# Pacing the first weight loads: each of the third to eighth waits for the landing of the one two places in front

## What was changed

From the third item on (`i == 2`, v0) the issue waits for a landing: v0 for both halves of k0, q0 for k1, v1 for v0, q1 for q0, k2 for v1, q2 for q1. The ninth item and the later ones keep their own condition, but stand behind these in SyncE's program.

```diff
+AHEAD = 2
...
                         sp.dma_start(raw[0][:, part * width:(part + 1) * width], w_begin[part]).then_inc(begin_in[part], 16)
                     return
+                if i == AHEAD:
+                    sp.wait_ge(begin_in[FIRST_LOADS - 1], 16)
+                if AHEAD < i < RAW:
+                    landed = i - AHEAD
+                    sp.wait_ge(w_in[landed], loaded(landed))
                 width = chunk_width(item) * chunks_of(item)
```

## The computation

```python
h = rmsnorm(layernorm(x), ln_weight)
q, k, v = h @ w_q.T, ctx @ w_k.T, ctx @ w_v.T        # each 4096 x 512 weights
p = where(mask, softmax(where(mask, q k^T + position_bias, -inf)), 0)
x = x + layernorm(x) + (p v) @ w_out.T
g = layernorm(x)
x = x + ((silu(g @ Wg.T * ag) * (g @ Wu.T * au)) @ Wd.T) * ad
```

## Where the time went without the edit

| what | value |
|---|---|
| time, median of 3 runs | 159.07 us (158.6 to 159.19) |
| the profiled execution: time; span of its slowest core | 160.29 us; 157.3 us |
| spans of the 8 cores | 156.0 to 157.3 us |
| busy TensorE / VectorE / ScalarE | 150.6 / 126.9 / 118.3 us |
| moved by the DMA engines | 46.01 MB |
| DMA busy share, GB/s in 4 to 8 us | 0.84, 236 |
| the same in 8 to 12, 12 to 16 us | 1.03, 293; 0.95, 303 |
| the same in 16 to 20, 20 to 24, 24 to 28 us | 1.02, 330; 1.03, 350; 1.00, 338 |
| the same in 40 to 60, 60 to 80, 80 to 100 us | 1.00, 338; 1.01, 336; 1.00, 331 |
| SyncE issues k1, v0, q0, v1 at | 2.57, 3.46, 4.01, 4.79 us |
| SyncE issues q1, k2, q2 at | 6.05, 6.81, 7.51 us |
| SyncE issues v2, k3 (ninth and tenth item) at | 14.38, 18.85 us |

### Profiler output for the unedited kernel

The page is one execution under the profiler, slowest core; times in us unless marked ns, Lnnn a source line. Parts: engine busy times, 40 slices in busy tenths (PEclk is TensorE's granted clock), DMA queues, the critical chain, the costliest instruction groups (busy, mean ns, idle before and its releaser), DMA issues.

```text
span 157.3 us, 2285 instructions; the slowest of 8 cores (156.0 to 157.3 us)
## 1 busy us (share of the span) xinstructions
PE 150.6 (96%) x817; PEld 128.6 (82%) x817; DVE 126.9 (81%) x154; ACT 118.3 (75%) x214; POOL 18.6 (12%) x24
## 2 busy tenths in 40 slices
PE   6499999999999999999999999999999999999993
PEld 6399959888888888888888888898887877889872
DVE  0121047998998999996989997999997899999993
ACT  3101037999899999995899998999999849977620
POOL 1014005003300050030501100003000005100000
PEclk9999999999999999999999999999999999999999
DMA  6899999999999999999999999999999999997001
GB/s 99 238 291 296 342 336 345 325 339 343 308 365 323 354 325 340 314 319 347 363 306 315 335 323 362 344 296 350 329 346 309 304 307 316 343 222 200 14 0 67
DMA packets 8185, 46.01 MB, mean 292 GB/s; under 512 B 912, under 2 KB 1168, under 8 KB 3440
## 3 DMA queue, kind: packets, MB, share of 16 engines
q1 hardware_dynamic: 8176, 45.89, 91.1%
HBM read 45.62 MB, written 0.26 MB: 292 GB/s over the span
## 4 chain that ended last, share of the span: by engine, by line
PE 79%; DVE 8%; ACT 6%; DMA 4%; issue 1%; SPq 0%; ACTq 0%
PE bank L723 52%; PE bank L809 9%; DVE w_lo L533 5%; PE bank L894 4%; DMA raw<-in_w_begin 4%; PE bank L884 3%; PE bank L916 3%; ACT w_hi L378 2%; PE bank L784 2%; PE bank L903 2%; PE bank L845 2%; PE bank L931 1%; ACT nrm L414 1%; DVE negmax L553 1%; ACT pr L414 1%
## 5 line engine op out<-in xcount | busy, mean ns | idle before, releaser
L533 DVE TENSOR_TENSOR w_lo<-raw,w_hi 128x1024 fp32r<-128x1024 f32 (+1 forms) x68 | 81.8, 1240 | 6.9 <-ACT w_hi L378 6.7
L378 ACT ACTIVATE w_hi<-raw 128x1024 fp32r<-128x1024 f32 (+1 forms) x68 | 67.3, 1039 | 0.6 <-DMA raw<-in_wq 0.4
L723 PE MATMUL bank<-w_hi,cT_hi 128*128 128x512 f32 x56 | 22.9, 409 | 0.0
L343 POOL TENSOR_TENSOR bias<-bias,maskadd 128x512 f32<-128x512 f32 x8 | 13.3, 1664 | 80.5 <-DMA bias<-in_bias 80.5
L723 PE MATMUL bank<-w_hi,cT_lo 128*128 128x512 f32 x56 | 22.0, 392 | 0.0
L723 PE MATMUL bank<-w_hi,xT_hi 128*128 128x512 f32 (+1 forms) x52 | 20.5, 394 | 0.0
L723 PE MATMUL bank<-w_hi,xT_lo 128*128 128x512 f32 (+1 forms) x52 | 19.3, 381 | 0.0
L723 PE MATMUL bank<-w_lo,cT_hi 128*128 128x512 f32 x56 | 15.2, 391 | 0.0
L723 PE MATMUL bank<-w_hi,at_hi 128*128 128x512 f32 x36 | 14.7, 408 | 0.2 <-ACT at_hi L432 0.2
L723 PE MATMUL bank<-w_lo,xT_hi 128*128 128x512 f32 (+1 forms) x52 | 14.1, 380 | 0.0
L723 PE MATMUL bank<-w_lo,at_hi 128*128 128x512 f32 x36 | 13.8, 396 | 0.0
(11 more groups left out here) (94 smaller groups left out, 219.4 us busy)
## 6 DMA issues: line engine op xcount, KB each, us to landing
raw<-in_wv SPq DMA_DIRECT2D x8, 1024.0 KB, 21.3
raw<-in_wq SPq DMA_DIRECT2D x8, 1024.0 KB, 22.1
raw<-in_wo SPq DMA_DIRECT2D x8, 1024.0 KB, 22.3
raw<-in_wk SPq DMA_DIRECT2D x7, 1024.0 KB, 22.5
raw<-in_wgu SPq DMA_DIRECT2D x4, 1024.0 KB, 21.4
bias<-in_bias SPq DMA_DIRECT2D x8, 256.0 KB, 22.8
raw<-in_wd SPq DMA_DIRECT2D x2, 1024.0 KB, 20.6
raw<-in_wgu_last SPq DMA_DIRECT2D x2, 704.0 KB, 22.1
```

The costliest lines, as they stand in the source:

```text
L343: pool.tensor_tensor(bm[g % BIAS][:, :, :], bm[g % BIAS][:, :, :], maskadd[:, :, :].broadcast_to([P, HG, S]), ALU.add).then_inc(bm_ready, 1)
L378: act.activation(part_of(w_hi, item, piece), part_of(raw, item, piece), ACT.Copy, scale=scale)\
L533: dve.tensor_tensor(part_of(w_lo, item, piece), part_of(raw, item, piece), part_of(w_hi, item, piece), ALU.subtract).then_inc(lo_ready, 1)
L723: return pe.matmul(dst, stationary[part][0:rows, c, :], chunk_of(ring, item, c, cols), start=first, stop=last)
```

## On the chip

The edit cost 1.5% of the run time.

The changed kernel took 161.69 us as the median of 4 runs (160.94 to 162.2), against 159.08 us before (158.6 to 159.19). The ratio is 1.0154, with a 95% interval from 1.0115 to 1.0192: about 2.5 us slower. The profiled execution took 161.61 us; its slowest core, core 5, spans 159.0 us, the same core 157.0 us before.

The account below looks back on a forecast made before the run. TensorE, almost back to back from 7.60 us, was taken to bound the kernel, with k0's first half the only load on the chain. -0.2 us at the start and +0.3 leaking through gave 159.2 us, range 158.0 to 161.4.

Parts of the forecast that it names:

- an earlier first half of k0: Kernel start: the change can help only by landing this half earlier; at most a few tenths, -0.2 us in the sum.
- just covered, by 0.2 us: Paced loads: one 1 MB item still queued lasts 3.1 us, against a latency of about 2.9 us per load.
- the slowest hardly: Paced loads: DMA engines that run ahead of the others may idle, the slowest hardly; no size given.
- mostly absorbed: Loads up to q2: landings 0.5 to 1.5 us later, mostly absorbed, since v2 was copied at 38.26 us without wait.
- leaking through: Later loads: the part of their later landings that reaches the kernel's time, +0.3 us.
- The room: Later loads: spare time before use; TensorE wants v1 at 28.11 us, over 3 us after its first half copy.
- The late issue of the ninth item: v2, issued at 14.38 us before, now behind q2 at about 26 us: still early enough for a never empty queue.
- The way to the slower side: Six paced loads each lose about 1 us, buffers absorb about 3 of 6: 162 us; slower by over 0.5%: 0.33.

## Looking back

### Why the prediction was wrong

The main cause of the slower time: with at most one 1 MB item left in the queue at each issue, the core's DMA engines ran dry before the released load brought its first data. The stretch from 16 to 32 us moved at 296 GB/s on the mean of the cores and not at 333, the weights came late, and the kernel lost 2.5 us (ratio 1.0154). With the wait on the item three places in front, two left in the queue, the rate was 339 GB/s and the ratio 0.9987 (0.9959 to 1.0016); with the wait on the item directly in front, none left, the kernel took 177.08 us in the one run that can be compared.

Step by step, of a prediction that put 159.2 us in a range up to 161.4:

- It held that the change could help only by an earlier first half of k0, worth 0.2 us. The earlier start came: TensorE began on k0 at 6.51 us on the mean of the eight cores and at 6.68 before, and on k1 at 13.05 and 13.66. A gain in the time did not: in the changed kernel later loads ate it up, and with the wait three places in front, where the first loads are thinned out as well, the interval of the ratio holds 1.
- The step that failed: one item in reserve was to last 3.1 us, the latency to be 2.9 us, "just covered, by 0.2 us". Both ends were wrong in kind. The latency was taken from issue to landing of a 256 KB load at the start of the kernel, and the reserve was taken as a whole item at the moment of the landing. On core 5 of the changed kernel only 513 KB of k2 were left when q1's landing was seen, 1.4 us at 377 GB/s, and the data of the load issued at that moment came 2.3 us later. 1.4 does not cover 2.3; about 0.9 us of near emptiness followed, which is the stretch from 29.5 to 31.0 us with 229, 98 and 0 GB/s. That engines of the 16 which ran ahead might idle was said, and set aside with "the slowest hardly"; the traces don't say how much of the missing half item was such running ahead and how much was the lag of the landing behind the last byte.
- The other failed step: 0.5 to 1.5 us of later landings by q2 were to be "mostly absorbed", with 0.3 us leaking through. The lateness itself came out at 1.4 us on the mean of the cores, inside that range, but at 3.6 us on core 5 (36.41 in place of 32.81 us), and the time is that of the slowest core. And little was absorbed: on core 5 the second group's scores came 2.65 us later. TensorE did not stand waiting for v1's products, but for qT, a small copy that ScalarE makes behind v1's copy (1.57 us idle). The room was read from core 0, where ScalarE had waited 0.22 us for v1 and 0.38 us for q1, where v1's products came over 3 us after its first half copy, and where no load but the first half of k0 stood on the chain that ended last. Core 0 was the late one of the eight, its k1 products began at 15.08 us and those of the others at 13.07 to 13.96, so every load seemed early there. The other seven showed waits of 0.76 to 1.80 us for v1 and 1.13 to 2.12 us for q1 before the change, and on core 3 of the kernel before, q1's load and its copy stood on the chain (start us, length us, what):

```profile
6.11 21.78 DMA raw<-in_wq
27.91 2.01 ACT w_hi L378 x2
```

  ScalarE's timeline on core 5 of the kernel before:

```profile
22.91 2.00 ACT L378 ACTIVATE w_hi<-raw 128x1024 fp32r<-128x1024 f32 x2 [1.06 <-DMA raw<-in_wv]
...
27.55 2.01 ACT L378 ACTIVATE w_hi<-raw 128x1024 fp32r<-128x1024 f32 x2 [2.12 <-DMA raw<-in_wq]
```

  ScalarE was standing ready for these loads already, and their lateness went straight on to it: on core 5 it began both copies 1.11 us later after the change.
- The late issue of the ninth item was judged harmless. It came at 28.25 us on core 0 and 29.03 on core 5 and not at 26, and the judgement held: with only that item held back until 26.95 us, and the second to eighth issued at once, the ratio was 1.0007 (0.9968 to 1.0046).
- The way to the slower side was named: six loads losing about 1 us each, 162 us at the end. Its mechanism is the measured one. That its 162 us lie close to the measured 161.69 us is partly luck: it counted 6 us lost and 3 of them absorbed, where 1.8 us of transfer were missing on the mean of the cores in 16 to 32 us, 2.5 us on core 5, and most of it came through.

Two rules of the Trainium skill bear on it. The Trainium skill, "DMA: Bandwidth & Descriptors", section "Two DMAs through the same engine are not ordered", says that nothing orders DMAs across the 16 engines. By that rule, a landing comes when the last of them is done while others are in the next item already; the half item left at q1's landing is in line with it, though a landing that shows late would leave less as well. The Trainium skill, on the same page, section "Latency and other measured facts", gives the access latency of the HBM as 0.2 us on average and 2 us at high load. Issue to first data of 0.8 to 1.3 us for the first load of the kernel (issued at 0.72 us, first bytes between 1.5 and 2.0 us) and 2.3 us at 28.66 us points the same way. But with nothing else in the core's own queue, in the kernel that waits on the item directly in front, it was anything from 0.9 to 2.2 us, and no run here separates the memory from the rest of the path.

### What to carry to other kernels

A wait on a landing that gates the next load needs a reserve in the queue that outlasts the refill, counted at the moment at which the landing is seen: here one 1 MB item was too little, by about 0.9 us where it was read, and two were enough, with nothing gained over issuing all at once. Read the room of a load on all cores, not on the slowest alone: the slowest may be so for another reason, and then every load looks early on it; and a lateness that is small on the mean may be large on the core that sets the time. Look behind an engine's wait for a small copy at what that copy's engine does in front of it; here a load was hidden there.

### What the runs showed of the hardware

- Windows of half a microsecond show an empty queue where the averages show little: the page's slice around it (27.8 to 31.8 us on core 5) reads 7 tenths and 264 GB/s, while half a microsecond in it went down to 0 GB/s. Over 16 to 32 us the share was 0.89 on that core, the rate 280 GB/s and not 331.
- With nothing else in the queue (core 0 of the kernel that waits on the item directly in front) the first data came 0.9 to 1.2 us behind the issue in five of seven rounds and 1.9 and 2.2 us in two, and the landing came 0.35 us or a little more after the last sizeable data. The 1 MB in between took 3.3 to 4.3 us where no other load came behind it, against 3.15 at 333 GB/s. The Trainium skill, "DMA: Bandwidth & Descriptors", section "Anatomy of one DMA — SWDGE (gpsimd) path", puts the fixed cost of a DMA on that path at about 2.0 us and says that it is "dominated by completion latency, not setup latency". On these loads, issued by SyncE, the two ends together are roughly of that size, 1.3 to 2.9 us, but the larger part lay ahead of the first byte.
- TensorE's clock fell when it was starved. On core 0 of the kernel that waits on the item directly in front, TensorE stood idle for 3.08, 2.06 and 3.45 us before it went on at 14.60, 25.97 and 35.53 us. Each time the granted clock read 1.00 (2.4 GHz) through the idle time and 0.50 (1.2 GHz) soon after work was taken up: in 16 to 19, 26.5 to 28.5 and 36.5 to 39.5 us. On core 5 of the changed kernel, with idle times of 1.57 and 1.20 us, it stayed at 1.00.
